# Router products moved into the attention stage, f32r rank products, and the marks on another DMA queue

### What does this kernel compute?

```python
def attention(x, ctx, wo):                      # 16 heads of 16, ctx is 375 long
    q, k, v = heads(layernorm(x)), heads(ctx), heads(ctx)
    return relu(merge(softmax(q @ k.T + mask) @ v) @ wo.T)

def gate(xf, gw, gb):                           # 32 experts in 8 groups of 4
    scores = softmax(xf @ gw + gb)
    group_scores = sum(top_k(scores by group, 2))
    masked = where(group among the best 4, scores, -inf)
    return top_k(masked, 4)                     # 4 experts of each token and their weights

x = x + attention(x, ctx, wo)
xn = layernorm(x)
y = sum over the 4 chosen experts e: weight_e * ((silu(xn @ w1e) * (xn @ w3e)) @ w2e)
z = (silu(xn @ sw1) * (xn @ sw3)) @ sw2         # shared expert, 256 inner columns
out = x + y + z
```

### Which lines change?

There are four edits.

1. `xf` and three semaphores move out of the experts block. In the attention block TensorE, in place of the four warming products, turns batches 0 to 6 into banks 0 to 3 (eight transposes when `xn_ok` has reached 4, six when it has reached 7). ScalarE copies them in four pieces, between its copy of the last `att` and its last root. TensorE then makes the router products of seven batches (`route`), in the bank that held the sums. In the experts block only batch 7 is turned, copied (by ScalarE alone) and multiplied; its end starts `lg`.
2. `sel`, `ones` and `earlier` get the type f32r. GpSimd makes the constants in fp32 in the tile `above` and copies them; VectorE waits for that ahead of `choose`, which uses `above`. Readers of `sel` on VectorE see it as fp32. All three hold only 0 and 1.
3. Of the shared expert, TensorE makes `shared_up` 0 and 1 ahead of the rank products and 2 and 3 behind them. VectorE makes `shared_h` 0 and 1 behind `cw`, 2 and 3 behind `slots`.
4. The marks are issued by ScalarE, behind its copies of `cwT`, when `scattered` is complete. SyncE issues only the loads, and waits for `hs` before them, whose source `sil` lies in `xg`.

```diff
+        def route(pe, b):
+            for k in range(DK):
+                ins = nc.tensor.matmul(ps[0:S, LOGITS, b * E:(b + 1) * E], xf[:, k, b * S:(b + 1) * S],
+                                       gw_sb[:, k, :], start=(k == 0), stop=(k == DK - 1))
+            return ins
...
                 project(B - 1)
-                warm(4, S_BANK)
+                for c, own_batches in ((0, range(0, B // 2)), (1, range(B // 2, B - 1))):
+                    pe.wait_ge(xn_ok, own_batches.stop)
+                    for k in range(DK):
+                        for b in own_batches:
+                            at = (b - own_batches.start) * S
+                            ins = nc.tensor.transpose(ps[:, 2 * c + k, at:at + S], normed[:, b, k * P:(k + 1) * P], ident[0:S, 0:S])
+                        ins.then_inc(xT_full, 1)
+
+                pe.wait_ge(sums_ok, B)
+                for b in range(B - 1):
+                    if b in (0, B // 2):
+                        pe.wait_ge(xf_by_act, 2 if b == 0 else 4)
+                    route(pe, b)
...
                 copy_att(B - 1)
+                for n, (lo, hi, k) in enumerate(((0, B // 2, 0), (0, B // 2, 1), (B // 2, B - 1, 0), (B // 2, B - 1, 1))):
+                    act.wait_ge(xT_full, n + 1)
+                    nc.scalar.copy(xf[:, k, lo * S:hi * S], ps[:, n, 0:(hi - lo) * S]).then_inc(xf_by_act, 1)
                 roots(B - 1, B, 4)
...
-            ones = sbe("ones", [S, P])
-            earlier = sbe("earlier", [S, S])
+            ones = sbe("ones", [S, P], F32R)
+            earlier = sbe("earlier", [S, S], F32R)
...
-            sel = sbe("sel", [S, B, E])
+            sel = sbe("sel", [S, B, E], F32R)
...
+                sp.wait_ge(hs_ok, 2 * NSH)
                 sp.wait_ge(scattered, 16 * B * TOPK)
                 load(0)
-                sp.dma_start(marks[:], xs.rearrange("(j p) d -> p j d", p=P)[:, :, D:DR]).then_inc(marks_in, 16)
...
+                pool.tensor_copy(ones[:], ones1[:]).then_inc(ones_ok2, 1)
+                pool.wait_ge(ones_ok2, 3)
+                pool.tensor_copy(earlier[:], earlier1[:]).then_inc(ones_ok2, 1)
...
+                b = B - 1
+                pe.wait_ge(xn_ok, B)
+                for k in range(DK):
+                    ins = nc.tensor.transpose(ps[:, 5, k * S:(k + 1) * S], normed[:, b, k * P:(k + 1) * P], ident[0:S, 0:S])
+                ins.then_inc(xT_full, 1)
+                pe.wait_ge(xf_by_act, 5)
+                route(pe, b).then_inc(logits_ok, 1)
...
-                for u in range(2 * NSH):
+                for u in range(2):
                     shared_up(u)
...
+                for u in range(2, 2 * NSH):
+                    shared_up(u)
                 pe.wait_ge(cw_ok, 1)
...
+                act.wait_ge(xT_full, 5)
+                nc.scalar.copy(xf[:, :, (B - 1) * S:B * S], ps[:, 5, 0:DK * S].rearrange("p (k s) -> p k s", k=DK)).then_inc(xf_by_act, 1)
...
+                act.wait_ge(scattered, 16 * B * TOPK)
+                act.dma_start(marks[:], xs.rearrange("(j p) d -> p j d", p=P)[:, :, D:DR]).then_inc(marks_in, 16)
...
-                for c in range(NCH):
-                    dve.wait_ge(xT_full, DK * c + 2)
-                    nc.vector.tensor_copy(xf[:, 1, c * CT:(c + 1) * CT], ps[:, DK * c + 1, 0:CT]).then_inc(xf_by_dve, 1)
...
                 dve.wait_ge(const_ok, 5)
+                dve.wait_ge(ones_ok2, 4)
                 chained(choose(keep[:], gs[:], GROUPS, KEEP_GROUPS, restart_g))
-                shared_h(0)
```

More of the change, by code:

```diff
@@ L9 @@
 F32 = mybir.dt.float32
+F32R = mybir.dt.float32r
 U32 = mybir.dt.uint32
@@ L735, in experts @@
             rows = b13[0:S]
+            ones1 = above[:].rearrange("s b e -> s (b e)")[:, 0:P]
+            earlier1 = above[:].rearrange("s b e -> s (b e)")[:, P:P + S]
             sil = xg[:].rearrange("p q d -> p (q d)")[:, 0:2 * CT].rearrange("p (u c) -> p u c", u=2)
@@ L780, in _ @@
                 pool.wait_ge(ones_ok2, 1)
-                pool.affine_select(out=earlier[:], in_=ones[:, 0:S], compare_op=ALU.is_gt, fill=0.0, base=0,
+                pool.affine_select(out=earlier1[:], in_=ones1[:, 0:S], compare_op=ALU.is_gt, fill=0.0, base=0,
                                    pattern=[[1, S]], channel_multiplier=-1).then_inc(ones_ok2, 1)
+                pool.tensor_copy(ones[:], ones1[:]).then_inc(ones_ok2, 1)
+                pool.wait_ge(ones_ok2, 3)
+                pool.tensor_copy(earlier[:], earlier1[:]).then_inc(ones_ok2, 1)
                 pool.wait_ge(slots_ok, 2)
@@ L911, in _ @@
             def _(act):
-                for c in range(NCH):
-                    act.wait_ge(xT_full, DK * c + 1)
-                    nc.scalar.copy(xf[:, 0, c * CT:(c + 1) * CT], ps[:, DK * c, 0:CT]).then_inc(xf_by_act, 1)
+                act.wait_ge(xT_full, 5)
+                nc.scalar.copy(xf[:, :, (B - 1) * S:B * S], ps[:, 5, 0:DK * S].rearrange("p (k s) -> p k s", k=DK)).then_inc(xf_by_act, 1)
                 act.wait_ge(lmax_ok, 1)
```

42 lines of the change are left out of this document (14 added, 28 removed).

### Where does the old version spend its time?

One profiled execution on the slowest core, in us unless ns is written; L12 is line 12 of the kernel. 1 busy time (PEld: TensorE's weight loads), 2 busy tenths in 40 slices (PEclk: granted clock), 3 DMA queues, 4 the chain that ended last, 5 costly groups with the idle time before them and its releaser, 6 DMA issues.

```text
span 366.8 us, 7134 instructions
## 1 busy us (share of the span) xinstructions
PE 288.6 (79%) x2301; PEld 202.4 (55%) x2301; DVE 222.6 (61%) x708; ACT 151.0 (41%) x403; POOL 182.3 (50%) x188
## 2 busy tenths in 40 slices
PE   8999999999999999999893000299999999999000
PEld 3467666666666676564651000177877787786000
DVE  1778877777766787458697000146666666666097
ACT  1366666666666765423100000044545555554000
POOL 7367756575665666010057776005555565656300
PEclk9999999999999999999997555579999999999655
DMA  6786797959776600049112323825455455542495
GB/s 154 208 68 180 232 274 211 305 153 307 239 246 201 210 0 2 2 131 294 35 37 90 92 90 102 101 73 165 152 161 157 155 161 154 164 155 78 146 243 170
DMA packets 54014, 55.92 MB, mean 152 GB/s; under 512 B 18926, under 2 KB 45563, under 8 KB 53467
## 3 DMA queue, kind: packets, MB, share of 16 engines
q1 hardware_dynamic: 49610, 43.94, 44.6%
q0 software_dynamic: 4368, 11.52, 9.7%
HBM read 35.03 MB, written 20.41 MB: 151 GB/s over the span
## 4 chain that ended last, share of the span: by engine, by line
PE 27%; issue 18%; DVE 4%; DMA 3%; SPq 2%; POOL 1%; POOLq 0%; DVEq 0%
PE ps L873 14%; PE ps L888 7%; DVE x L1111 4%; PE ps L865 4%; PE ps L882 2%; DMA xg<-expert_rows 2%; SPq L748 1%; DMA b<-expert_out 1%; POOL expert_out L794 1%; DMA expert_out<-hs,to 1%; POOLq L1119 0%; SPq L747 0%; SPq L757 0%; DVE hs L1083 0%; SPq L753 0%
## 5 line engine op out<-in xcount | busy, mean ns | idle before, releaser
L289 POOL TENSOR_SCALAR z<-z,zmax 112x375 f32<-112x375 f32 x64 | 79.0, 1247 | 52.0 <-DVE zmax L555 51.9
L794 POOL DMA_INDIRECT expert_out<-hs,to x59 | 56.8, 962 | 57.9 <-DVE hs L1083 55.6
L555 DVE CUSTOM_DVE_ANT_0 z<-ps,mask_sb 112x375 f32<-112x375 f32 x128 | 62.5, 546 | 29.3 <-PE ps L368 29.3
L483 ACT ACTIVATE pT<-ps 125x336 f32<-125x336 f32 x128 | 50.7, 448 | 38.0 <-PE ps L345 37.6
L873 PE MATMUL ps<-w,xgT 128*128 x236 | 63.5, 393 | 0.0
L345 PE MATMUL ps<-ident,z 112*125 112x112 f32 x384 | 56.6, 283 | 0.2 <-ACT pT L483 0.2
L345 PEld LDWEIGHTS ps<-ident,z 112*125 112x125 f32 x384 | 47.3, 188 | 15.4 <-ACT pT L483 7.3
L865 PE MATMUL ps<-ident,xg 128*128 128x128 f32 x118 | 23.6, 283 | 40.1 <-DMA xg<-expert_rows 40.1
L789 POOL DMA_INDIRECT expert_rows<-normed,slots x32 | 32.5, 1015 | 35.1 <-DVE normed L1054 25.7
L873 PEld LDWEIGHTS ps<-w,xgT 128*128 128x128 f32 x236 | 43.4, 195 | 9.9 <-issue 4.9
L1098 DVE TENSOR_TENSOR hb<-ps,b 128x256 f32<-128x256 f32 x59 | 25.1, 425 | 35.3 <-PE ps L873 34.6
(11 more groups left out here) (159 smaller groups left out, 365.3 us busy)
## 6 DMA issues: line engine op xcount, KB each, us to landing
xg<-expert_rows SPq DMA_DIRECT2D x59, 128.0 KB
expert_rows<-zero SPq DMA_DIRECT2D x14, 512.0 KB, 10.0
w2s<-in_L_ffn_w SPq DMA_DIRECT2D x2, 2048.0 KB, 9.4
b<-in_L_ffn_b SPq DMA_DIRECT2D x2, 2048.0 KB, 14.3
b<-expert_out SPq DMA_DIRECT2D x8, 448.0 KB, 9.2
ctx_sb<-in_ctx SPq DMA_DIRECT2D x8, 375.0 KB
mask_sb<-in_mask_Bx1xSxS_ff SPq DMA_DIRECT2D x8, 164.1 KB, 2.4
expert_out<-hs,to POOLq DMA_INDIRECT x59
```

The source lines that it names most:

```text
L289: pool.tensor_scalar(z[:, n % RING, :], z[:, n % RING, :], zmax[:, n % RING:n % RING + 1], None, ALU.subtract).then_inc(by_pool, 1)
L483: nc.scalar.activation(pT[:, n % RING, :], ps[0:KP, T_BANK + at % 2, 0:KT * S], ACT.Exp).then_inc(ring_read, 1)
L555: nc.vector.tensor_tensor_reduce(out=z[:, n % RING, :], in0=ps[0:S, S_BANK + j, 0:SK], in1=mask_sb[:, b % 2, :], scale=-1.0 if j in ACT_HE ...
L794: pool.indirect_dma_start(ys, bass.IndirectOffsetOnAxis(ap=to[:, j:j + 1], axis=0), y_sb[:, j % 4, :], None).then_inc(y_sent[j % 4], 16)
```

### How long did it take before?

| What | us |
|---|---|
| median of 3 runs (367.47 to 368.68) | 367.78 |
| the profiled execution, its own time | 368.61 |
| its span, first to last instruction | 366.8 |
| TensorE busy | 288.6 (79%) |
| VectorE busy | 222.6 (61%) |
| GpSimd busy | 182.3 (50%) |
| ScalarE busy | 151.0 (41%) |
| mean DMA rate | 152 GB/s |

### What did the forecast say?

One chain (logits, selection, ranks, slots, scatter, marks, loads) was taken to bound the kernel's middle; 2.7 + 1.2 + 2.0 + 0 + 1.0 = 6.9 us off 367.78 gave 360.9, range 359.7 to 362.2 (chance 0.50), wide range 358.2 to 363.6.

### Did it help?

The kernel now needs 1.2% less time.

The changed kernel takes 364.03 us (median of 18 runs, 362.76 to 368.01), the kernel before, run beside it, 368.63 (18 runs, 367.47 to 370.57). The ratio of the means is 0.988 (95% interval 0.9855 to 0.9905): faster by 1.2%, which is 4.4 us; the medians differ by 4.6. Forecast were 6.9 us. The span of the profiled execution fell from 366.8 to 364.0.

What follows compares the result with a forecast made beforehand.

Steps and rivals of the forecast that it cites:

- C: Rank products between the end of `sel` and `over`: one-pass products shorten 4.27 us to 2.3, gaining 2.0 us.
- E: Start of the expert loop: marks issued on ScalarE's queue bring the first `hb` earlier, gaining 1.0 us (-1.5 to +2.9).
- A: Router stage: seven batches turned and multiplied early, so `lg` starts at 162.05 instead of 164.75, gaining 2.7 us.
- D: Shared-expert work and owner table put behind the ranks: covered by the scatter's 43.6 us, so 0 us.
- B: VectorE's selection chain ahead of `sel`: two shared-expert products leave it, gaining 1.2 us.
- Rival 3: Loop start: marks starved by six loads and the clock rises late, sum 4.4 us, time 363.4; chance 0.12.
- Rival 1: Loop start: loads and marks finish together as before, only the earlier issue is won, time 361.5; chance 0.14.

### Why was the prediction wrong?

The direction was right. The size was not (4.4 to 4.6 us against 6.9). The time, 364.03, lies above the forecast's 359.7 to 362.2 and 0.4 us above the wide range's 363.6. Part of that is the base: the kernel before has a median of 368.63 in these runs, and the forecast started from 367.78. Counted as a gain from that base, the wide range (358.2 to 363.6) was 4.2 to 9.6 us and holds the result near its lower end. That it came so near is partly luck: C and E were 1.2 and 2.1 us too high and A 0.5, and D was 1.3 too low, which hid part of it. The steps that failed are the one-pass price in C, the gain from the second queue in E, and the zero in D. By its own steps:

- **A, 2.7 us.** Mechanism and size held where the clock stayed up: 7.90 against 7.78. TensorE's products ended at 162.51 in the attention block, 1.1 us later against the first `normed` than the warming had; 1.0 was forecast. What I did not count is the clock in this stretch: with a fall the term is 1.7 to 2.4, on average about 2.2.
- **B, 1.2 us.** It held to the hundredth: 13.27 to 12.07, and 12.06 to 12.08 in all 14 profiles with the edit.
- **C, forecast 2.0, measured 0.8.** This is the first mis-sized term. The low clock was foreseen. The error was the sentence "If one pass is a quarter of this". A small product is as long as its weight load. The fp32 product has two such loads (0.224 us at 2.4 GHz), the f32r product one of the same length (0.111), so one pass halves it. At 1.2 GHz it is 0.214, the old time again, so the eight count products took 1.71 us where they had taken 1.79. Most of the 0.8 us comes from the eight prefix products ahead of them, 1.54 us instead of 2.24 from start to start. My "bounds" even had the right row, two records for one fp32 product, and I read passes where loads counted. The Trainium skill, page "TensorE: Matmul & The Clock Gate", section "LDWEIGHTS (loading the stationary operand)", has the rule that would have told me: a load takes the number of weight columns divided by 1.2 in ns, whatever the rows. That is 107 ns for 128 columns, and the run at 2.4 GHz agrees with 0.111 us; the page names no clock, and at 1.2 GHz the run gave 0.213.
- **D, forecast 0, measured 1.6 gained, 1.3 on average** of three profiles of either kernel (43.57, 43.47, 43.47 against 41.97, 42.08, 42.54). "These 43.6 us are one block that the change does not shorten" was wrong: moving the owner table behind `hs` 2 and 3 took two large VectorE operations off the first two scatters. The row held the sign (1.86 us for the first scatter), but no second scatter stood beside it to compare. The Trainium skill, page "GPSIMD Engine Reference", section "1. Specifications", says that GpSimd's SBUF interfaces are shared with VectorE and that instructions with two SBUF inputs contend. The traces agree: scatters waited for the end of the comparison, which has both inputs in SBUF, and not for the reduction or for instructions with an input in PSUM.
- **E, forecast 1.0 gained, measured 0.7 lost at the third `hb` and 1.2 at the end of the span** (about 1.1 on average). This is the second and larger miss. The failed step is that marks on their own queue would be delayed by only 1.2 us and VectorE's first `hb` would come earlier; it came at 10.07 us after the first load instead of 9.69. Rival 3 described it: the pieces of 32 bytes landed 8.5 us after issue instead of 6.2, the clock rose during an early burst (233.4 us), fell in the wait for marks (236.8) and came back at 240.2. I gave it 0.12. Rival 1 (loads and marks finish together as before) did not come true: the loads got through first (block 1 was turned 3.9 us after the first load instead of 7.0 in the kernel before) and the small pieces paid. The Trainium skill, page "DMA: Bandwidth & Descriptors", section "Issuing engines are not separate DMA queues", says that starting DMAs from several engines saves only the sequencer's time. These traces show more: the order in which the transfers were served changed as well.
- **The sum.** With the averages it is 2.2 + 1.2 + 0.8 + 1.3 - 1.1 = 4.4 us, and the medians say 4.0 (on the second chip) and 4.6. The first pair of profiles gives 5.0, and its spans show 2.8, because its attention stage was 2.1 us late, which no term has.

With C and E as forecast, D's 1.6 would have carried the sum to 8.5.

### What carries over to other kernels?

Price a product with few moving columns by its weight load: count the loads, their columns and the clock, not the passes. When a transfer is moved to another queue, look first at who waits for it in program order; here moving four VectorE instructions by three blocks was worth 3.5 us, and moving the transfer lost 1.1. Work taken from in front of TensorE's products can leave a gap that halves their clock, so two edits that each look free must be priced together: the ranks without f32r cost 8.0 us behind that gap, against 4.3 without it. And where GpSimd issues indirect DMAs on the critical chain, keep VectorE's instructions with two SBUF operands out of that stretch, the long ones first.

### What did the runs show of the hardware?

- An f32r product of 112 x 128 weights with 32 moving columns takes 0.111 us at 2.4 GHz and 0.213 at 1.2, with 256 moving columns 0.231 at 1.2, and with weights of 32 columns 0.054 at 1.2. The fp32 product takes 0.224 and 0.43.
- GpSimd's indirect DMA instruction takes 0.94 us. If it starts while VectorE runs an instruction with two SBUF inputs, it ends 0.81 to 0.83 us after that one does, up to 1.95 us in all beside one of 1.2 us. An input in PSUM or a reduction does not hold it (0.94 us).
- 7552 pieces of 32 bytes land in 6.2 to 6.9 us behind one row load on the same queue (four profiles), and in 8.3 to 8.7 us on another queue beside the loads (twelve).
